# Flamingo block on 8 cores: the maximum as a row of the stack, a new order of the queues, sums over ScalarE's products on TensorE

## The chip, the cores and the metric

The kernel runs on 8 cores of one Trainium2 chip. Each core takes 4 of the 32 sequences and works alone; there is no traffic between cores. The metric is the device time in microseconds of the slowest core. A core has five engines with a queue each: TensorE (PE), VectorE (DVE), ScalarE (ACT), GpSimd (POOL) and SyncE (SP), which here only issues DMAs. An engine runs its queue strictly in order and waits on semaphores, so the order written for each engine is part of the kernel.

## The reference

For each sequence (128 tokens, width 128) four residual blocks follow one another, each on the layer-normed x:

```
x += tanh(g_xattn[0]) * causal_softmax_attention(ln(x), ctx, ctx)     # 16 heads of 8
x += tanh(g_ffn[0])   * mixture(ln(x))     # 20 experts, the two best by softmax gate, y += g_e * (x @ We_e + be_e)
x += tanh(g_xattn[1]) * causal_linear_attention(ln(x), ctx, ctx)      # feature elu + 1, 16 heads of 8
x += tanh(g_ffn[1])   * sign_mlp(ln(x))    # weights +1/-1, 256 -> 512 -> 512 -> 128, relu
```

All is fp32. The kernel keeps that precision on fp16 matmuls by splitting a value into a high and a low fp16 part and adding the products.

## The kernel before, in words

A core holds 4 sequences (`NB`), in two halves of 2 (`HB`). The order in each engine's queue is written out by hand at the end of each engine's function, as a list of calls of small helpers; nothing plans it. A helper of one name can exist on several engines (`maxima` on TensorE and VectorE). `keep_warm` and `keep_clock` issue matmuls whose result nobody reads.

**Stacks.** Queries and keys of a head, 8 rows, are stacked with their low parts and a mask in quadrants of 32 partitions (`Qst`, `Kst`): rows 0 to 2 of each group of four are parts, row 3 (`PARTS`) is the mask, which comes by DMA. DMAs on SP's queue write the parts (`stack`), after which SP issues the load of `We` (the experts, 1280 KB) and others.

**Softmax attention.** Per sequence b there are 16 heads in 4 places, taken two places (a pair) at a time. TensorE's `maxima(b, pair)` writes the masked scores to S0 and S1; VectorE's `maxima(b)` reduces each to negated maxima, in fp16. TensorE's `maxima_turned(b)` transposes these to M0, ScalarE's `maxima_turned(b)` copies them to `mT` (L297). TensorE's `scores(b, pair)` writes the transposed scores to S2 and S3 (L1032) and adds the negated maxima with 8 matmuls that pick a row of `mT` by a column of `sel` (L1039). ScalarE takes exponentials (L305), GpSimd zeroes what is not causal (`causal`, L507), and TensorE's `weigh_values` adds values and denominators (L1058) to P0 for half 0 and P1 for half 1. VectorE's `attention_out(h)` takes a reciprocal and a product for a half (L687, L688). `project_out`, `attention_added` finish the block. In TensorE's list `scores` of a sequence stand ahead of `weigh_values` of the one before. GpSimd's and ScalarE's lists carry the preparation of the experts between the exponentials: `experts_high` scales a quad of experts in place (L292) and casts it (L293), after waiting for `We`; `experts_low` subtracts (L513).

**Mixture.** `transposes(1, h)`, `mixture_input`, `gate_hidden`, `gate_logits` and VectorE's `gate(h, part)` give the gates. The products with all 20 experts, in quads, go to banks that VectorE consumes (`for_vector`, then `mix`, L763: X += gate * product) or that ScalarE consumes (`for_scalar`, then `scaled_products`, L341: MIX = gate * product). GpSimd's `fold` adds the four experts of a MIX tile, and successive tiles, with L530, L531 and L534. VectorE's `mixed(h)` adds the gated bias from P[h] (L775) and two folded tiles (L778).

**Linear attention and MLP.** VectorE and ScalarE form the query features (`queries1_min`, `_exp`, `_phi`, `_high`, `_low`), SP stacks them, TensorE's `linear_scores` multiplies with stacked values, VectorE masks one place of each pair (L807) and ScalarE copies the other, which GpSimd masks; `weigh_keys` and `linear_out` (L812) follow. Denominators need the running key sums: `linear_key_sums` (L986, into M1), copied by ScalarE's `key_sums`. In TensorE's list both halves' queries stand ahead of the first `linear_scores`. The MLP's weights are unpacked by `mlp_outer_weights` (VectorE, L825 to L828) and `mlp_hidden_weights` (ScalarE).

## Time and profile before

| | us |
|---|---|
| median of 3 runs (lowest to highest) | 123.0 (121.41 to 125.01) |
| profiled execution, its own time | 122.9 |
| span of the slowest core (5) | 121.2 |
| spans of the 8 cores | 115.5 to 121.2 |
| busy on core 5: PE / DVE / ACT / POOL | 102.2 / 80.4 / 57.5 / 52.6 |

The profiled execution's own time holds a little that lies outside the span from the first to the last instruction. A busy share is an average over the four blocks; what an engine costs is read in the stage where it is waited for. A busy TensorE says little, since the fillers count as busy and a matmul at half the clock is busy twice as long. The granted clock is given as a share of full speed: 1.00 is 2.4 GHz, 0.50 is 1.2 GHz.

### The profile page before, as it was taken

The numbers are of one execution on the slowest core, as the hardware profiler recorded it, in microseconds if no ns is written. First come the engines' busy times: TensorE is split into PE (matmuls) and PEld (weight loads), VectorE is DVE, ScalarE is ACT, GpSimd is POOL, SyncE is SP. The second block draws the span as 40 slices with busy tenths as digits, with TensorE's granted clock in tenths as the row PEclk, the third lists the DMA queues.
The fourth block names the chain that finished last, engine by engine and source line by source line (L and its number), as shares of the span: only waits on it lengthen the run. The fifth ranks groups of instructions, "written<-read, shape, count | busy, mean of one in ns | idle before, by whom it ended". The sixth has DMA issues, their size and how long they took to land.

```text
span 121.2 us, 2767 instructions; the slowest of 8 cores (115.5 to 121.2 us)
## 1 busy us (share of the span) xinstructions
PE 102.2 (84%) x1066; PEld 60.5 (50%) x1066; DVE 80.4 (66%) x215; ACT 57.5 (47%) x136; POOL 52.6 (43%) x105
## 2 busy tenths in 40 slices
PE   5899996866998996999389999998979785897981
PEld 1166464636766765453142334444433543695960
DVE  4354079690077763499999576996788978947541
ACT  0444600547748448399569287502125933413330
POOL 7755560745629546006305739560507914420000
PEclk9999999555589999999965799999999999999997
DMA  2893322990000000000000000000101000000001
GB/s 67 195 268 96 101 86 60 308 345 9 5 3 5 3 5 0 0 5 0 0 0 0 0 0 0 0 0 5 46 22 41 24 5 0 0 5 0 9 34 43
DMA packets 5048, 5.44 MB, mean 45 GB/s; under 512 B 748, under 2 KB 4588, under 8 KB 4908
## 3 DMA queue, kind: packets, MB, share of 16 engines
q1 hardware_dynamic: 4508, 4.34, 12.2%
q10 hardware_dynamic: 528, 0.93, 2.5%
q8 instruction: 8, 0.13, 0.4%
q14 instruction: 4, 0.03, 0.1%
HBM read 3.44 MB, written 0.26 MB: 31 GB/s over the span
## 4 chain that ended last, share of the span: by engine, by line
PE 38%; DVE 22%; DMA 12%; ACT 10%; issue 8%; POOL 5%; SPq 2%; DVEq 0%; POOLq 0%
DMA We<-in_We 8%; PE P L1058 4%; DMA WA<-in_wa 4%; PE P L1160 3%; DVE xn L634 3%; DVE rden L687 3%; PE S L1191 3%; ACT MIX L341 3%; POOL rstd L469 2%; PE S L1039 2%; PE S L1086 2%; DVE X L763 2%; PE M L1066 2%; PE M L940 2%; PE P L1129 2%
## 5 line engine op out<-in xcount | busy, mean ns | idle before, releaser
L682 DVE TENSOR_REDUCE negmax<-S 128x4 f16<-128x512 f32 x16 | 10.3, 681 | 9.4 <-PE S L1010 9.4
L1124 PE MATMUL M<-WH,XH 128*128 128x512 f16 x65 | 14.9, 380 | 0.0
L507 POOL TENSOR_SCALAR_AFFINE_SELECT EX<-EX 128x512 f32<-128x512 f32 x16 | 10.2, 663 | 8.7 <-ACT EX L305 8.7
L341 ACT ACTIVATE MIX<-S,gates 128x128 f32<-128x128 f32 x40 | 11.1, 377 | 3.6 <-PE S L1088 3.5
L305 ACT ACTIVATE EX<-S 128x512 f32<-128x512 f32 x16 | 8.7, 595 | 8.5 <-PE S L1039 8.5
L469 POOL TENSOR_TENSOR rstd<-veps,halfneg 128x2 f32<-128x2 f32 x8 | 5.7, 714 | 14.8 <-DVE veps L629 14.7
L763 DVE SCALAR_TENSOR_TENSOR X<-S,gates,X 128x128 f32<-128x128 f32 x28 | 9.2, 344 | 3.1 <-PE S L1088 2.8
L634 DVE TENSOR_SCALAR xn<-X,mv,rstd 128x128 f32<-128x128 f32 x16 | 7.7, 524 | 4.3 <-POOL rstd L469 4.3
L513 POOL TENSOR_TENSOR WL<-We,WH 128x512 f16<-128x512 f32 x5 | 5.9, 1175 | 10.2 <-ACT WH L293 10.2
L530 POOL TENSOR_TENSOR MIX<-MIX 128x512 f32<-128x512 f32 x5 | 6.3, 1267 | 8.8 <-ACT MIX L341 8.7
L1124 PEld LDWEIGHTS M<-WH,XH 128*128 128x128 f16 x65 | 6.1, 98 | 7.3 <-issue 0.3
L1129 PE MATMUL P<-still 128*128 128x512 bf16 x19 | 7.8, 533 | 1.5 <-DVE still L844 1.5
L1039 PE MATMUL S<-mT,sel 128*128 128x128 f16 x64 | 6.2, 254 | 2.5 <-ACT mT L297 2.5
L1086 PE MATMUL S<-WH,XH 128*128 128x512 f16 x17 | 7.1, 420 | 1.4 <-DVE X L763 1.1
L1087 PE MATMUL S<-WL,XH 128*128 128x512 f16 x17 | 7.2, 424 | 0.0
L1058 PE MATMUL P<-EX,Vpad 128*32 128x128 f32 x128 | 7.1, 296 | 0.0
L1088 PE MATMUL S<-WH,XL 128*128 128x512 f16 x17 | 7.1, 416 | 0.0
L1058 PE MATMUL P<-EX,OnesPad 128*32 128x128 f32 x128 | 6.9, 291 | 0.0
L1039 PEld LDWEIGHTS S<-mT,sel 128*128 128x128 f16 x64 | 4.6, 114 | 3.9 <-ACT mT L297 3.3
L544 POOL TENSOR_SCALAR_AFFINE_SELECT EX<-EX 128x512 f32<-128x512 f32 x8 | 4.9, 636 | 1.9 <-ACT EX L364 1.8
L954 PE MATMUL M<-idf,xn 128*128 128x128 f32 x12 | 2.5, 292 | 3.6 <-DVE xn L634 3.6
L364 ACT COPY EX<-S 128x512 f32<-128x512 f32 x8 | 4.4, 588 | 2.3 <-PE S L1146 2.2
(221 smaller groups left out, 227.6 us busy)
## 6 DMA issues: line engine op xcount, KB each, us to landing
We<-in_We SPq DMA_DIRECT2D x1, 1280.0 KB, 9.9
Qst<-QS SPq DMA_DIRECT2D x12, 64.0 KB, 1.9
kbits<-in_kbits SPq DMA_DIRECT2D x1, 448.0 KB, 7.6
WB<-in_wb ACTq DMA_DIRECT2D x1, 400.0 KB, 7.2
Kst<-KS SPq DMA_DIRECT2D x6, 64.0 KB, 1.9
Vst<-VS SPq DMA_DIRECT2D x3, 128.0 KB, 8.0
X<-in_x SPq DMA_DIRECT2D x2, 128.0 KB, 4.0
ctxT<-in_ctxT ACTq DMA_DIRECT2D x2, 128.0 KB, 4.2
```

The lines of the kernel that those rows point to most:

```text
L305: A.activation(EX[n % (2 * PLACES)][:, :, :].rearrange("s q t -> s (q t)"), AB[i % 2][:, :], ACT.Exp)\
L341: last = A.activation(MIX[SFIRST[h] + k][:, j, e * D:(e + 1) * D], AB[j][:, e * D:(e + 1) * D], ACT.Identity, scale=gates4[:, HB * h + j, ...
L469: g.tensor_tensor(rstd[:, half], veps[:, half], halfneg[:, half], ALU.pow).then_inc(S["ln_rstd"], 1)
L507: g.affine_select(out=ex[:, :, :], in_=ex[:, :, :], compare_op=ALU.is_ge, fill=0.0, base=0, pattern=[[0, QUADS], [1, T]], channel_multipli ...
L634: last = v.tensor_scalar(xn[:, b, :], X[:, b, :], mv[:, b, 0:1], rstd[:, b:b + 1], ALU.subtract, ALU.mult)
L682: vb.later(v.tensor_reduce(negmax[:, b, i, 0:QUADS], VB[i % 2][:, :].rearrange("t (q s) -> t q s", q=QUADS), AX.X, ALU.max, negate=True))
L763: ins = v.scalar_tensor_tensor(X[:, b, :], XP[n % len(XP)][:, e * D:(e + 1) * D], gates4[:, b, x:x + 1], X[:, b, :], ALU.mult, ALU.add)
L1039: last = mm(AB[i % 2][:, cols(q)], sel[:, k:k + 1].broadcast_to([128, T]), mT[:, b, :], start=False, stop=q == QUADS - 1)
L1058: last = mm(P[h][quad(q), at:at + T], lhs, EX[n % (2 * PLACES)][:, q, :], start=(j, part, i) == (0, 0, 0), stop=(j, part, i) == (HB - 1, 1 ...
L1086: mm(ps[:, :], XH[:, cols(b)], high, start=True, stop=False)
L1124: mm(M0[:, :], XH[:, cols(0)], WH[:, 0:EQ, :].rearrange("d e n -> d (e n)"), start=True, stop=True)
L1129: mm(ps[:, :], still[:, 0:128], still[:, :], start=True, stop=True)
```

## The change

- **The maximum as a stack row.** Row `MAXROW` = 19 of each quadrant of `Kst` holds 1 from the mask's DMA. The negated maxima go into column 19 of `negmax`; TensorE copies the queries' stack of a sequence to M0 through the identity and adds the turned maxima, and ScalarE copies M0 back over `Qst` (`maxima_placed`). `scores` then needs no `sel` matmuls and waits for the placing at its start. `sel`, `sel32`, their DMA, the cast and `mT` go.
- **Weighing.** `weigh_values` accumulates one sequence at a time (P0 for even, P1 for odd sequences, the second half of a sequence pair in the other columns), and `attention_out` works per sequence. In TensorE's list `weigh_values(b - 1)` now stands ahead of `scores(b)`.
- **Experts.** `experts_high` is one instruction (scale and cast); `experts_low` on GpSimd scales `We` in place and then subtracts. Both are issued later in their queues; `linear_key_sums` writes S1 and stands behind the attention.
- **Mixture.** `fold` goes. TensorE's new `folded(h, k, j)` adds the four experts of a MIX tile to P[h] with four fp32 matmuls against the identity, on top of the gated bias, 40 matmuls in all; `mixed(h)` is one add. X2T and XH are both made from M0.
- **Order.** All lists up to the linear attention are new; half 0's linear scores stand ahead of half 1's linear queries. Fillers: 9 more `keep_warm` in the first sequence, 4 fewer later; `keep_clock` 31 instead of 65. `mlp_outer_weights` on VectorE moves from between two `maxima` to behind `moments(3, 0)`. On ScalarE's DMA queue the load of `WB` goes ahead of the masks.

```diff
         span = slice(EQ * k, EQ * k + EQ)
-        step(A.activation(We[:, span, :], We[:, span, :], ACT.Copy, scale=SCALE1))
-        A.copy(WH[:, span, :], We[:, span, :]).then_inc(S["we_high"], 1)
-
-    def maxima_turned(b):
+        A.activation(WH[:, span, :], We[:, span, :], ACT.Copy, scale=SCALE1).then_inc(S["we_high"], 1)
+
+    def maxima_placed(b):
         act.wait_ge(S["mT_ps"], b + 1)
-        A.copy(mT[:, b, :], M0[:, cols(b)]).then_inc(S["mT_ready"], 1)
+        A.copy(Qst[:, :, cols(b)], M0[:, :].rearrange("r (q t) -> r q t", q=QUADS)).then_inc(S["mT_ready"], 1)
...
     values_placed()
     turned(0, 1, S1)
+    queries_high(1)
     values1_high()
-    queries_high(1)
     gate_factors()
-    maxima_turned(0)
+    maxima_placed(0)
     exponentials(0, 0)
     keys1_exp()
     exponentials(0, 1)
+    maxima_placed(1)
+    exponentials(1, 0)
     experts_high(0)
-    maxima_turned(1)
-    exponentials(1, 0)
-    experts_high(1)
-    experts_high(2)
     exponentials(1, 1)
     keys1_placed()
-    maxima_turned(2)
-    key_sums()
+    maxima_placed(2)
     exponentials(2, 0)
+    experts_high(1)
     exponentials(2, 1)
-    maxima_turned(3)
+    maxima_placed(3)
     exponentials(3, 0)
     exponentials(3, 1)
     load_table(ACT.Gelu, 1)
+    experts_high(2)
+    key_sums()
     mixture_input(0)
     gate_gelu(0)
     load_table(ACT.Exp, 2)
-    experts_high(3)
     gate_exp(0)
     load_table(ACT.Gelu, 3)
+    experts_high(3)
+    scaled_products(0, 0, 0)
+    scaled_products(0, 0, 1)
+    gates_turned(0)
     experts_high(4)
-    scaled_products(0, 0, 0)
+    scaled_products(0, 1, 0)
     mixture_input(1)
     gate_gelu(1)
     load_table(ACT.Exp, 4)
-    scaled_products(0, 0, 1)
-    gates_turned(0)
     gate_exp(1)
-    for k in range(1, SQUADS[0]):
-        for j in range(HB):
-            scaled_products(0, k, j)
-    for j in range(HB):
-        scaled_products(1, 0, j)
+    scaled_products(0, 1, 1)
+    scaled_products(0, 2, 0)
+    scaled_products(0, 2, 1)
+    scaled_products(1, 0, 0)
     gates_turned(1)
-    for j in range(HB):
-        scaled_products(1, 1, j)
     turned(2, 0, M0)
+    scaled_products(1, 0, 1)
     queries1_exp(0)
+    scaled_products(1, 1, 0)
     queries1_high(0)
-    turned(2, 1, M0)
-    queries1_exp(1)
-    queries1_high(1)
+    scaled_products(1, 1, 1)
+    mlp_hidden_weights()
     linear_scores(0, 0)
     linear_scores(0, 1)
     linear_scores(1, 0)
     linear_scores(1, 1)
-    mlp_hidden_weights()
+    turned(2, 1, M0)
+    queries1_exp(1)
+    queries1_high(1)
     linear_scores(2, 0)
     linear_scores(2, 1)
...
         pool.wait_ge(S["we_high"], k + 1)
         span = slice(EQ * k, EQ * k + EQ)
+        step(g.tensor_scalar(We[:, span, :], We[:, span, :], SCALE1, None, ALU.mult))
         g.tensor_tensor(WL[:, span, :], We[:, span, :], WH[:, span, :], ALU.subtract).then_inc(S["we_low"], 1)
...
-    def fold(h, k):
...
     ranks()
-    residual(bo0, "bo_ready", 1, "xb_ready")
     causal(0, 0)
     causal(0, 1)
+    causal(1, 0)
+    causal(1, 1)
     experts_low(0)
-    causal(1, 0)
+    causal(2, 0)
+    residual(bo0, "bo_ready", 1, "xb_ready")
+    causal(2, 1)
     experts_low(1)
-    causal(1, 1)
-    experts_low(2)
-    causal(2, 0)
-    causal(2, 1)
     causal(3, 0)
     causal(3, 1)
     inverse_deviation(1, 0)
+    pool.wait_ge(S["normed"], HALVES + 1)
+    experts_low(2)
     experts_low(3)
     inverse_deviation(1, 1)
+    pool.wait_ge(S["normed"], 2 * HALVES)
     experts_low(4)
-    for k in range(SQUADS[0]):
-        fold(0, k)
-    fold(1, 0)
     inverse_deviation(2, 0)
-    fold(1, 1)
+    denominators(0)
+    residual1(0)
     inverse_deviation(2, 1)
-    for h in range(HALVES):
-        denominators(h)
     for b in range(HB):
         for pair in range(2):
             linear_masked(b, pair)
-    for h in range(HALVES):
-        residual1(h)
+    denominators(1)
+    residual1(1)
...
-    def maxima(b):
-        for i in range(PLACES):
+    def maxima(b, pair):
+        for i in (2 * pair, 2 * pair + 1):
             n = PLACES * b + i
             dve.wait_ge(S["max_ps"], n + 1)
             if n == 0:
                 dve.wait_ge(S["pads_ready"], 1)
-            vb.later(v.tensor_reduce(negmax[:, b, i, 0:QUADS], VB[i % 2][:, :].rearrange("t (q s) -> t q s", q=QUADS),
+            vb.later(v.tensor_reduce(negmax[:, b % 2, :, i, MAXROW], VB[i % 2][:, :].rearrange("t (q s) -> t q s", q=QUADS),
                                      AX.X, ALU.max, negate=True))
-    def attention_out(h):
-        dve.wait_ge(S["pv_done"], PLACES * HB * (h + 1))
-        step(v.reciprocal(rden[:, hcols(h)], P[h][:, HW:W]))
-        v.tensor_tensor(On[:, hcols(h)], P[h][:, 0:HW], rden[:, hcols(h)], ALU.mult).then_inc(S["o_ready"], 1)
+    def attention_out(b):
+        k, j = divmod(b, HB)
+        dve.wait_ge(S["pv_done"], PLACES * (b + 1))
+        step(v.reciprocal(rden[:, cols(b)], P[j][:, k * HW + T:k * HW + 2 * T]))
+        v.tensor_tensor(On[:, cols(b)], P[j][:, k * HW:k * HW + T], rden[:, cols(b)], ALU.mult).then_inc(S["o_ready"], 1)
...
     keys_low(1)
+    maxima(0, 0)
     queries_low(1)
+    maxima(0, 1)
     values1_low()
-    maxima(0)
+    maxima(1, 0)
     keys1_min()
+    maxima(1, 1)
     output_prepared()
-    maxima(1)
+    maxima(2, 0)
     keys1_phi()
-    rest_prepared()
-    maxima(2)
-    mlp_outer_weights()
-    maxima(3)
+    maxima(2, 1)
     attention_out(0)
+    maxima(3, 0)
+    maxima(3, 1)
+    attention_out(1)
     attention_added(0)
     moments(1, 0)
+    rest_prepared()
     normalise(1, 0)
-    attention_out(1)
+    attention_out(2)
     mixture_input_low(0)
+    attention_out(3)
+    attention_added(1)
     gate(0, 0)
-    attention_added(1)
+    gate(0, 1)
     moments(1, 1)
-    gate(0, 1)
+    mix(0, 0, 4)
     normalise(1, 1)
-    mix(0, 0, 4)
+    mix(0, 4, 7)
     mixture_input_low(1)
-    mix(0, 4, 10)
+    mix(0, 7, 10)
     gate(1, 0)
     gate(1, 1)
-    mix(1, 0, 8)
     mixed(0)
     moments(2, 0)
-    mix(1, 8, 11)
+    mix(1, 0, 4)
     normalise(2, 0)
+    mix(1, 4, 7)
+    queries1_min(0)
+    mix(1, 7, 9)
+    queries1_phi(0)
+    mix(1, 9, 11)
+    queries1_low(0)
     mix(1, 11, 14)
-    queries1_min(0)
     mixed(1)
-    queries1_phi(0)
     moments(2, 1)
-    queries1_low(0)
+    linear_scores(0, 0)
+    linear_scores(0, 1)
     normalise(2, 1)
+    linear_scores(1, 0)
+    linear_scores(1, 1)
+    queries1_min(1)
     reciprocals(0)
-    queries1_min(1)
     queries1_phi(1)
     queries1_low(1)
-    linear_scores(0, 0)
-    linear_scores(0, 1)
-    linear_scores(1, 0)
-    linear_scores(1, 1)
-    reciprocals(1)
     linear_out(0)
     linear_added(0)
     moments(3, 0)
+    mlp_outer_weights()
     linear_scores(2, 0)
     normalise(3, 0)
     linear_scores(2, 1)
     mlp_input_low(0)
     linear_scores(3, 0)
     linear_scores(3, 1)
+    reciprocals(1)
...
-        mm(M0[:, cols(b)], negmax[:, b, :, :].rearrange("t i c -> t (i c)"), idh[:, :], start=True, stop=True)\
-            .then_inc(S["mT_ps"], 1)
+        mm(M0[:, :], idh[:, :], Qst[:, :, cols(b)], start=True, stop=False)
+        for q in range(QUADS):
+            last = mm(M0[:, cols(q)], negmax[:, b % 2, q, :, :].rearrange("t i c -> t (i c)"), idh[:, :],
+                      start=False, stop=q == QUADS - 1)
+        last.then_inc(S["mT_ps"], 1)
...
+        if pair == 0:
+            pe.wait_ge(S["mT_ready"], b + 1)
         for q in range(QUADS):
             for i in pairs:
-                mm(AB[i % 2][:, cols(q)], Kst[quad(i), q, cols(b)], Qst[quad(i), q, cols(b)],
-                   start=q == 0, stop=False, tile_position=(QROWS * i, 0))
-        if pair == 0:
-            pe.wait_ge(S["mT_ready"], b + 1)
-        for i in pairs:
-            for q in range(QUADS):
-                k = QUADS * i + q
-                last = mm(AB[i % 2][:, cols(q)], sel[:, k:k + 1].broadcast_to([128, T]), mT[:, b, :],
-                          start=False, stop=q == QUADS - 1)
-            last.then_inc(S["exp_ps"], 1)
+                last = mm(AB[i % 2][:, cols(q)], Kst[quad(i), q, cols(b)], Qst[quad(i), q, cols(b)],
+                          start=q == 0, stop=q == QUADS - 1, tile_position=(QROWS * i, 0))
+                if q == QUADS - 1:
+                    last.then_inc(S["exp_ps"], 1)
     def weigh_values(b, i):
-        h, j = divmod(b, HB)
+        k, j = divmod(b, HB)
         n = PLACES * b + i
         pe.wait_ge(S["masked"], n + 1)
...
     def gated_bias(h):
         pe.wait_ge(S["gT_ready"], h + 1)
-        mm(P[h][:, 0:HW], gT[:, h, :], be_diag, start=True, stop=True).then_inc(S["bias_ps"], 1)
+        mm(P[h][:, 0:HW], gT[:, h, :], be_diag, start=True, stop=False)
+
+    def folded(h, k, j):
+
+        pe.wait_ge(S["ab_free"], MAXES + (SFIRST[h] + k) * HB + j + 1)
+        end = (k, j) == (SQUADS[h] - 1, HB - 1)
+        for x in range(EQ):
+            last = mm(P[h][:, cols(j)], idf[:, :], MIX[SFIRST[h] + k][:, j, x * D:(x + 1) * D], start=False, stop=end and x == EQ - 1)
+        if end:
+            last.then_inc(S["bias_ps"], 1)
...
     linear_keys()
     maxima(0, 1)
+    keep_warm(M1, 4)
+    maxima_turned(0)
+    maxima(1, 0)
+    keep_warm(M1, 2)
+    scores(0, 0)
+    maxima(1, 1)
+    keep_warm(M1, 3)
+    scores(0, 1)
     output_bias()
-    for b in range(NB):
+    for b in range(1, NB):
         for pair in range(2):
             if b + 1 < NB:
                 maxima(b + 1, pair)
             if pair == 0:
                 maxima_turned(b)
+            weigh_values(b - 1, 2 * pair)
+            weigh_values(b - 1, 2 * pair + 1)
+            if (b, pair) == (HB + 1, 1):
+                pe.wait_ge(S["wo_ready"], 1)
+                project_out(0, "o_ready", HB, Wo0, M1, "y_ps")
             scores(b, pair)
-            if (b, pair) == (1, 0):
-                linear_key_sums()
-            if b >= 1:
-                weigh_values(b - 1, 2 * pair)
-                weigh_values(b - 1, 2 * pair + 1)
-            if (b, pair) == (HB + 1, 0):
-                pe.wait_ge(S["wo_ready"], 1)
-                pe.wait_ge(S["z_ready"], 1)
-                project_out(0, "o_ready", Wo0, M1, "y_ps")
+    for i in range(PLACES):
+        weigh_values(NB - 1, i)
+    linear_key_sums()
     pe.wait_ge(S["mT_ready"], NB)
-    weigh_values(NB - 1, 0)
-    weigh_values(NB - 1, 1)
     transposes(1, 0, M0)
-    weigh_values(NB - 1, 2)
-    weigh_values(NB - 1, 3)
-    keep_warm(AB[0], 3)
+    keep_warm(AB[0], 2)
     gate_hidden(0)
-    keep_warm(AB[0], 2)
+    project_out(1, "o_ready", NB, Wo0, M1, "y_ps")
     gate_logits(0)
-    project_out(1, "o_ready", Wo0, M1, "y_ps")
     for_vector(0, 0, 0)
+    for_scalar(0, 0, 0)
     for_vector(0, 0, 1)
-    for j in range(HB):
-        for_scalar(0, 0, j)
+    for_scalar(0, 0, 1)
     for_vector(0, 1, 0)
-    keep_warm(M0, 5)
+    keep_warm(M0, 4)
     gates_turned(0)
+    for_vector(0, 1, 1)
     transposes(1, 1, M0)
-    for_vector(0, 1, 1)
+    for_scalar(0, 1, 0)
+    for_scalar(0, 1, 1)
     gate_hidden(1)
+    gated_bias(0)
+    folded(0, 0, 0)
+    folded(0, 0, 1)
     gate_logits(1)
-    for j in range(HB):
-        for_scalar(0, 1, j)
-    gated_bias(0)
     for_vector(1, 0, 0)
+    for_scalar(0, 2, 0)
+    folded(0, 1, 0)
     for_vector(1, 0, 1)
-    for j in range(HB):
-        for_scalar(0, 2, j)
+    for_scalar(0, 2, 1)
+    folded(0, 1, 1)
     for_vector(1, 1, 0)
-    for j in range(HB):
-        for_scalar(1, 0, j)
+    for_scalar(1, 0, 0)
+    folded(0, 2, 0)
+    for_scalar(1, 0, 1)
+    folded(0, 2, 1)
+    gates_turned(1)
     for_vector(1, 1, 1)
-    gates_turned(1)
+    for_scalar(1, 1, 0)
+    transposes(2, 0, M0)
+    gated_bias(1)
+    folded(1, 0, 0)
     for_vector(1, 2, 0)
-    for j in range(HB):
-        for_scalar(1, 1, j)
+    pe.wait_ge(S["rest_ready"], 1)
+    linear_queries(0)
+    for_scalar(1, 1, 1)
+    folded(1, 0, 1)
     for_vector(1, 2, 1)
-    gated_bias(1)
-    pe.wait_ge(S["rest_ready"], 1)
-    keep_clock(20)
-    transposes(2, 0, M0)
-    linear_queries(0)
-    keep_clock(24)
-    transposes(2, 1, M0)
-    linear_queries(1)
-    keep_clock(8)
+    folded(1, 1, 0)
+    folded(1, 1, 1)
+    keep_clock(3)
     linear_scores(0, 0)
     linear_scores(0, 1)
-    keep_clock(5)
+    keep_clock(4)
     linear_scores(1, 0)
     linear_scores(1, 1)
+    transposes(2, 1, M0)
     weigh_keys(0)
+    linear_queries(1)
     weigh_keys(1)
-    project_out(0, "o1_ready", Wo1, Y1[0], "y1_ps")
+    project_out(0, "o1_ready", 1, Wo1, Y1[0], "y1_ps")
+    keep_clock(16)
     linear_scores(2, 0)
     linear_scores(2, 1)
```

## Rows read from the trace of the kernel before

**Rows 1.** Cores: span from first to last instruction, mean granted clock.

```profile
core 3: 115.5 us, clock 0.964
...
core 5: 121.2 us, clock 0.909
```

**Rows 2.** The page's part 2, core 5: TensorE's granted clock in 40 slices of 3.03 us.

```profile
PEclk9999999555589999999965799999999999999997
```

**Rows 3.** Windows of 1 us, core 5: length, busy PE, PEld, DVE, ACT, POOL, clock, DMA.

```profile
19.00:20.00 1.00, 0.31 (x8) 0.25 (x8) 1.00 (x2) 0.00 (x0) 0.00 (x0) 1.00 0.00 0
20.00:21.00 1.00, 1.00 (x23) 0.61 (x20) 0.96 (x5) 0.27 (x1) 0.06 (x1) 0.80 0.75 162
...
59.00:60.00 1.00, 0.20 (x2) 0.00 (x0) 0.96 (x4) 0.73 (x2) 0.00 (x0) 1.00 0.00 0
...
61.00:62.00 1.00, 0.68 (x3) 0.14 (x2) 1.00 (x5) 0.28 (x1) 0.00 (x0) 0.78 0.00 0
```

**Rows 4.** Timeline, core 5, attention: start, us, engine, line, operation, idle before it.

```profile
14.97 0.40 PE L1005 MATMUL S<-Kst,Qst 32*128 32x128 f16 x8
...
26.93 0.63 ACT L292 ACTIVATE We<-We 128x512 f32<-128x512 f32 x1 [1.60 <-DMA We<-in_We]
...
28.11 0.26 ACT L297 CAST mT<-M 128x128 f16<-128x128 f32 x1
...
48.56 0.44 PE L954 MATMUL M<-idf,xn 128*128 128x128 f32 x2 [1.20 <-DVE xn L634]
```

**Rows 5.** Groups of instructions, attention: count, busy us, mean ns, idle before.

```profile
L682 DVE TENSOR_REDUCE negmax<-S 128x4 f16<-128x512 f32 x16 | 10.3, 681 | 9.4 <-PE S L1010 9.4
...
L507 POOL TENSOR_SCALAR_AFFINE_SELECT EX<-EX 128x512 f32<-128x512 f32 x16 | 10.2, 663 | 8.7 <-ACT EX L305 8.7
...
L305 ACT ACTIVATE EX<-S 128x512 f32<-128x512 f32 x16 | 8.7, 595 | 8.5 <-PE S L1039 8.5
...
L687 DVE RECIPROCAL rden<-P 128x256 f32<-128x256 f32 x2 | 3.5, 1757 | 2.2 <-PE P L1058 2.2
```

**Rows 6.** The chain that ended last, core 5: start, us, what.

```profile
10.83 0.89 PE S L945 x8
...
28.43 1.04 PE S L1039 x8
...
31.28 1.87 PE P L1058 x32
...
37.42 0.62 PE S L1039 x8
38.04 1.01 PE P L1058 x32
```

**Rows 7.** Timeline, core 5: first mix, last add of the mixture, `linear_out(1)`.

```profile
58.63 0.34 DVE L763 SCALAR_TENSOR_TENSOR X<-S,gates,X 128x128 f32<-128x128 f32 x1
...
83.70 0.88 DVE L778 TENSOR_TENSOR X<-X,MIX 128x256 f32<-128x256 f32 x2
...
105.51 0.42 DVE L812 TENSOR_TENSOR On<-P,rden 128x256 f32<-128x256 f32 x1 [0.22 <-PE P L1160]
```

**Rows 8.** Timeline, core 5: first matmuls of two products that follow one another.

```profile
69.14 0.38 PE L1086 MATMUL S<-WH,XH 128*128 128x512 f16 x1
...
69.79 0.38 PE L1086 MATMUL S<-WH,XH 128*128 128x512 f16 x1
```

**Rows 9.** Groups of instructions on GpSimd in the mixture.

```profile
L530 POOL TENSOR_TENSOR MIX<-MIX 128x512 f32<-128x512 f32 x5 | 6.3, 1267 | 8.8 <-ACT MIX L341 8.7
L513 POOL TENSOR_TENSOR WL<-We,WH 128x512 f16<-128x512 f32 x5 | 5.9, 1175 | 10.2 <-ACT WH L293 10.2
...
L531 POOL TENSOR_TENSOR MIX<-MIX 128x256 f32<-128x256 f32 x5 | 3.7, 739 | 0.4
```

**Rows 10.** VectorE: group and tile view of L778 (ns min/median/max), timeline of the MLP weights.

```profile
L778 DVE TENSOR_TENSOR X<-X,MIX 128x256 f32<-128x256 f32 x4 | 2.7, 677 | 0.1
...
L778 DVE TENSOR_TENSOR X<-X,MIX x4: 424/626/1031, 75.0 to 84.2; 128x256 f32<-128x256 f32 x4
...
35.23 0.41 DVE L826 TENSOR_SCALAR w<-kbits 128x512 f16<-128x512 uint8 x1
...
36.72 0.61 DVE L828 TENSOR_SCALAR w<-w,sg 128x512 f16<-128x512 f16 x1
```

90 lines of the change are left out of this document (35 added, 55 removed).

## The prediction

> **What bounds the kernel now.** I read the cores first [rows 1]: core 5 ends last, 121.2 us at a mean clock of 0.909, while core 3, at 0.964, ends 5.7 us earlier with the same work. The row of granted clock [rows 2] says why: slices 8 to 11 of core 5, about 21 to 33 us, stand at half (1.2 GHz), and slices 21 to 23, 61 to 70 us, lie partly there. The windows [rows 3] show what went ahead of each fall: TensorE is busy 0.31 of the microsecond from 19 on, and the clock falls in the next one; it is busy 0.20 of the one from 59 on, and 61 to 62 is the first low one there. Then the attention: its first maxima run at 14.97, and `transposes(1, 0)`, which opens the mixture of experts, at 48.56 [rows 4]. In those 33.6 us VectorE is busy 10.3 with maxima, ScalarE 8.7 with exponentials, GpSimd 10.2 with masks [rows 5], so no engine is full; the stage is a chain of hand-overs with two faults in it. ScalarE sits behind the load of `We` until 26.93, so the turned maxima of sequence 1 are copied only at 28.11 [rows 4]. And at 1.2 GHz a pair of `weigh_values` takes 1.87 us instead of 1.01, the eight `sel` matmuls 1.04 instead of 0.62 [rows 6]. VectorE starts the mixing at 58.63 and ends it at 84.58 (83.70 + 0.88), and `linear_out(1)` runs at 105.51 [rows 7]; from there to the end is one chain of MLP work that the change leaves alone.
>
> I rebuild core 5 by the new queues at full clock, one stage after another, and compare each with its length now. The sum is made against the profiled execution: 122.9 us, of which 1.7 lie outside its span of 121.2. The median of the runs is 123.0, so nothing is shifted.
>
> **Attention, 33.6 now.** Gone are the 64 `sel` matmuls (0.62 a pair of heads, eight pairs) and the copy of mT. Added per sequence: one matmul of 512 columns, 0.22 by the spacing of the products (0.65 for three [rows 8]), four of 128 columns, a quarter of that each, and ScalarE's copy of 128x512 into the stack, which I price like the exponential of that size, 0.60 [rows 5]. So the link from maximum to exponential is about 0.2 longer, four times over. No row shows a maximum that travels in the stack; the bounds are no change, if it hides under the scores of the pair before, and 0.6 longer each, 2.4 in all; I take 0.2 each, as the removed matmuls stood in the same link.
> Nine bf16 fillers stand where TensorE idled at 18 to 20. The prologue for sequence 0 ends about 24.0, as now, for the reduces set it (two at 0.68 a pair, and the matmuls for the next pair between them). Then six turns of maxima, two `weigh_values` (1.01), scores: 2.4, 2.0, 3.3, 2.0, 2.1 and 2.4. The least is TensorE's own work, about 2.0; the long one waits for `keys1_placed` and the placing on ScalarE, behind a reciprocal on VectorE (128x128 now, so half of 1.76 [rows 5]). `experts_high(0)` still waits for `We`, issued 1 us later because `queries_low(1)` now follows `maxima(0, 0)` and SP sends `We` behind its stack; it lands near 28.0, one pair further on, and holds up `exponentials(1, 1)` by 0.3, at most 1.5. That is 38.2; the last exponentials 1.1, the last masks 1.2 (two at 0.66), the last values 0.5: 41.0. The key sums, moved to here, take 0.9 (four fp32 matmuls, 0.89 [rows 6]). `transposes(1, 0)` runs at 42.0: **-6.6 us**.
> ScalarE's work per expert quad halves, hidden. GpSimd gets a scaling per quad instead. Its cost lies between half of the two-input subtraction of that size and the whole of it, 0.59 to 1.18 [rows 9]; with one input I take 0.8. Two of them stand ahead of masks and are in the sum; at 1.18 they would add 0.4 each.
>
> **To the start of the mixing, 10.07 now.** `normalise(1, 0)` waits for GpSimd, which gives 1/sigma only behind the last mask, and `attention_out(2)` and `(3)` stand behind it on VectorE with 1.15 each. From 42.0: X2T 42.9, hidden 43.6, `attention_out(3)` 44.9, projection 45.6, logits 46.2, both parts of `gate(0)` 49.3, `moments(1, 1)` 50.2: 8.2 long, **-1.9 us**.
>
> **Mixing, 25.95 now.** Gone: GpSimd's ten adds, 6.3 + 3.7 us [rows 9], and VectorE's four, 2.7 us [rows 10]. In their place stand 40 fp32 matmuls of 128x128, 8.9 us by the row of four at 0.89 [rows 6]. TensorE's list from 46.2 on: 20 products at 0.65 [rows 8], 13.0; the folds, 8.9; transposes, turned gates, biases, hidden, logits, the first linear query and fillers, 5.7; 27.6 in all. I find two waits: 1.0 for the first bank of `mix(0, 0, 4)`, and 2.4 for product n = 7, because VectorE has `mixed(0)` ahead of `mix(1, ...)` and half 0's folds end only at 65.8, while the gates of half 1 are ready at 60.7. VectorE idles 5 us there. The last fold ends at 77.1, the last `mix` at 78.0, `mixed(1)` at 78.5: 28.3 long, **+2.3 us**. Half 0 is through 10 us earlier than now, but the stage as a whole is bound by TensorE and longer. The 44 fillers that stood around the linear queries lay in waits and are worth nothing themselves.
>
> **Linear attention, 20.93 now** (84.58 to 105.51). The scores of half 0 no longer wait for the queries of half 1. But VectorE serves both chains: moments, eight masked copies priced as the reduces of that size (0.68), two reciprocals of 1.76 [rows 5], normalisations, residual steps, and new in this place `mlp_outer_weights`, 2.1 us (35.23 to 37.33 [rows 10]), which now lies in an idle stretch of the attention. Walking its queue: scores of sequences 0 and 1 79.8 to 84, `queries1_low(1)` 88.3, `linear_out(0)` 88.8, MLP weights to 93.0, scores of sequence 2 from 93.4, `reciprocals(1)` 98.2 to 99.95, two `relu_low`, `linear_out(1)` starts at 101.3: 22.8 long, **+1.9 us**. The 16 fillers ahead of the scores of sequence 2 cost nothing as long as VectorE is the later one; if it is not, up to 3.4 (16 at 0.22).
>
> **Sum:** 121.2 - 6.6 - 1.9 + 2.3 + 1.9 = 116.9, say 117.0, plus 1.7 = **118.7 us**.
>
> VectorE's 128x256 adds take 0.42 to 1.03 beside GpSimd's [rows 10]. With the folds gone I took the short values. The Trainium skill (GPSIMD Engine Reference, Specifications) says that the two engines share their SBUF interfaces when a VectorE instruction has two SBUF inputs; the trace agrees. By that rule the scalings added on GpSimd would keep some values long, and the sum would be perhaps 0.5 higher.
>
> **Rivals.**
> *The attention's clock falls as now* (0.16). For: TensorE still waits between groups, and the groups are small. Against: both idle stretches ahead of today's fall get fillers. At half clock a turn takes about 3.7 instead of 2.4 (the ratios of [rows 6]); 13 us at half, today's length [rows 2], hold 3.5 turns: +4.5, 123.2. [...]
> *A short fall in the mixing* (0.14). 7.5 us at half, as now, but on an engine that is the bound: +3.8, 122.5.
> *A mixing that TensorE runs mostly at 1.2 GHz* (0.12), the slower end. Each microsecond at half adds half of one; from 13.6 us at half on, the kernel passes 125.5, and with all folds and half 1's products at half (17 us) it is 127. For: the folds make TensorE the bound where VectorE was. Against: in both dips of [rows 2] the clock came back while the engine was full.
> *A shorter tail* (0.12). If the scores of half 0 fill VectorE's waits wholly, 22.8 becomes the 18.6 of its own work: 114.5. Against: minimum, exponential, phi, high and low of half 1 still hand over one by one.
> *The change does not take away the wait for `We`*: it stays 1.5 instead of 0.3, 1.2 more, inside the range.
>
> **Numbers.** My own forecast has 0.46. The range is 114.0 to 124.0: down to the shorter tail, up over either single fall. A measurement of this kernel tells about 2% from no change: 120.5 and 125.5. Faster: 0.42 of the forecast's 0.46, and the shorter tail: 0.54. Same: the single falls and the rest of the forecast, 0.33. Slower: 0.13, the mixing at 1.2 GHz and both falls together.
>
> **What would show it.** `transposes(1, 0)` at 42 on core 5 and no half clock before it; mixing from 50; TensorE over 90% busy up to 77; `mixed(0)` near 66 with VectorE idle ahead of it; `mixed(1)` at 78 to 79; `linear_out(1)` near 101. I am wrong if four fold matmuls take other than 0.89, if the mixing at full clock is not near 28 us, or if `mixed(1)` to `linear_out(1)` falls under 21.

## The result and the profile after

The changed kernel takes 127.97 us (median of 4 runs, 127.71 to 128.59), the kernel before 122.22 in the same comparison (4 runs, 121.41 to 125.01). The ratio is 1.0508, with a 95% interval of 1.0421 to 1.0595. I had forecast 118.7 and a range of 114.0 to 124.0, so both number and sign are wrong. In some executions one die is slower as a whole, at a lower granted clock; the ratios leave those out, but several profiles read below are of such executions, and their cores are compared by the clock that each shows.

The profiled execution took 128.59 us. First the cores, then two rows of the page (40 slices of core 4's span, 3.17 us each, busy share and granted clock in tenths):

```profile
core 0: 123.2 us, clock 0.945
...
core 3: 119.9 us, clock 0.972
core 4: 126.8 us, clock 0.919
core 5: 123.2 us, clock 0.945
core 6: 121.6 us, clock 0.972
...
PE   5869987997966959488999199987819999398981
PEclk9999999999996899999999955899975699959999
```

Against [rows 2] the half clock of about 21 to 33 us is gone, as forecast. Falls stand elsewhere (slices counted from 0): 12 and 13, 23 to 25, 29 to 31, and 35. The busy row reads 1 in slice 22 and 1 in slice 29: TensorE stood still ahead of the second and third. The cores lie 6.9 us apart, by how many falls each has and how long they last, and the slowest one is the time.

The chain of waits of core 4 (start, us, engine, what, line) shows the second and third fall:

```profile
62.64 0.89 PE P L1115 x8
...
69.48 0.43 DVE X L758
...
71.62 0.88 DVE X L746 x3
72.54 0.39 PE S L1073
72.93 0.22 PE S L1074
73.15 0.36 PE S L1075
73.51 0.43 PE S L1073
...
76.36 2.00 PE P L1115 x8
...
91.12 1.67 DVE rden L777
...
94.33 0.42 DVE On L789
94.79 1.23 PE M L1053 x4
96.02 5.68 PE M L1122 x16
101.70 0.34 PE S L1144 x15
```

The matmuls of a product start 0.22 us apart at full clock (72.93 to 73.15), and from 73.51 on 0.43 apart: half clock, behind an idle TensorE. The 16 fillers (L1122) that I had costed at "nothing, up to 3.4" take 5.68 and stand on the chain: the linear scores of sequence 2 (L1144) wait for them. On core 5, the core of my sum, the timeline has (in brackets the idle time before and its releaser):

```profile
70.62 0.42 DVE L758 TENSOR_TENSOR X<-X,P 128x256 f32<-128x256 f32 x1 [5.10 <-PE P L1115]
73.69 0.61 PE L1073 MATMUL S<-WH,XH 128*128 128x512 f16 x1 [3.00 <-DVE X L746]
94.15 1.23 PE L1053 MATMUL M<-WB,On 128*128 128x128 f32 x4 [3.18 <-DVE On L789]
95.17 4.62 PE L1122 MATMUL M<-WH,XH 128*128 128x512 f16 x16
99.72 0.42 PE L1144 MATMUL S<-Qst,Vst 32*128 32x128 f16 x16
```

The mean granted clock of a window, by core, shows behind which waits the clock fell:

| window, after | wait ahead of it | cores under 1.00 |
|---|---|---|
| 14 to 36 us | (many short ones) | none |
| 36 to 42 | 1.69 us, masks of sequence 3 | 4 (0.72 to 0.77) |
| 46 to 52 | 2.30 or 2.31 on cores 1, 2, 5 and 6, 1.31 on the others, `project_out(1)` of the softmax attention | 1 (core 5, 0.50) |
| 53 to 60 | 1.78 or 1.79 on seven cores, a product | none |
| 72 to 80 | 2.99 to 3.00, product n = 7 | 7 (0.57 to 0.79) |
| 94 to 102 | 3.17 to 3.18, `project_out(0)` | 7 (0.60 to 0.88), core 3 earlier |
| 111 to 114 | 1.96, last projection | 1 (core 4, 0.50) |

So a wait of 3 us brought the fall on nearly every core of this execution, and waits of 1.3 to 2.3 us on some cores and not on others. Two windows with the same wait of 3 us ahead, of core 3 and of core 4 (length, busy time of TensorE and of the others, granted clock, DMA share, GB/s):

```profile
72.00:80.00 8.00, 7.73 (x47) 5.32 (x46) 5.74 (x21) 4.60 (x16) 1.54 (x3) 1.00 0.02 6
72.00:80.00 8.00, 7.46 (x23) 4.49 (x24) 2.81 (x11) 1.41 (x5) 0.00 (x0) 0.57 0.00 0
```

VectorE's 5 us of idle and TensorE's wait for product n = 7 are where I had put them (2.4 forecast, 3.00 measured). What I had not priced is what follows each idle: matmuls of a product of 0.61 instead of 0.38, a projection of 1.23 instead of 0.71. Two groups of the page:

```profile
L509 POOL TENSOR_SCALAR We<-We 128x512 f32<-128x512 f32 x5 | 7.5, 1499 | 7.3 <-ACT WH L290 5.9
L1115 PE MATMUL P<-MIX,idf 128*128 128x128 f32 x80 | 11.7, 295 | 0.3 <-ACT MIX L338 0.3
```

GpSimd's scaling of an expert quad takes 1.50 us, where I took 0.8 between bounds of 0.59 and 1.18. Behind each scaling stands GpSimd's subtraction (L510), and VectorE's subtraction L685 meets it. On core 5:

```profile
42.52 1.50 POOL L509 TENSOR_SCALAR We<-We 128x512 f32<-128x512 f32 x1 [0.72 <-DVE xn L615]
...
44.10 1.15 POOL L510 TENSOR_TENSOR WL<-We,WH 128x512 f16<-128x512 f32 x1
44.11 1.42 DVE L685 TENSOR_TENSOR XL<-X2T,XH 128x256 f16<-128x256 f32 x1 [0.49 <-ACT XH L308]
...
46.78 1.22 PE L1053 MATMUL M<-WA,On 128*128 128x128 f32 x4 [2.30 <-DVE On L670]
```

and on core 4, where L685 starts as that subtraction ends:

```profile
43.75 1.15 POOL L510 TENSOR_TENSOR WL<-We,WH 128x512 f16<-128x512 f32 x1
...
44.90 0.42 DVE L685 TENSOR_TENSOR XL<-X2T,XH 128x256 f16<-128x256 f32 x1 [1.62 <-ACT XH L308]
```

The 1.42 comes where the two subtractions start within 0.02 us of one another (cores 1, 2, 5 and 6); the scaling had ended by then, and what it did was to put the subtraction there.

Stage ends, all in us from the start of the span (the forecast is for core 5; [rows 4, 7] have before):

| | forecast | after, core 6 | after, core 5 | after, core 4 |
|---|---|---|---|---|
| `transposes(1, 0)` | 42.0 | 41.7 | 42.7 | 43.5 |
| mixing starts | 50.2 | 51.4 | 53.4 | 52.2 |
| `mixed(0)` | 65.8 | 68.6 | 70.6 | 69.5 |
| `mixed(1)` ends | 78.5 | 83.0 | 84.8 | 85.4 |
| `linear_out(1)` | 101.3 | 106.0 | 107.6 | 109.5 |
| span | 117.0 | 121.6 | 123.2 | 126.8 |

### The profile page after: what moved, and what is told of

Read it like the earlier page. It is cut to its first block, busy times and chain, and to the rows that moved or that the text cites. A ratio compares the mean times of both kernels' runs of the same rounds, so it can differ in the third digit from the quotient of the medians.

```text
span 126.8 us, 2758 instructions; the slowest of 8 cores (119.9 to 126.8 us)
## 1 busy us (share of the span) xinstructions
PE 101.4 (80%) x1066; PEld 64.1 (51%) x1069; DVE 75.7 (60%) x215; ACT 55.3 (44%) x131; POOL 49.4 (39%) x98
## 4 chain that ended last, share of the span: by engine, by line
PE 49%; DVE 21%; POOL 11%; ACT 6%; DMA 6%; issue 4%; SPq 1%; DVEq 0%
PE P L1115 6%; DMA WA<-in_wa 6%; PE M L1122 4%; PE P L1045 4%; DVE X L746 4%; POOL We L509 4%; POOL EX L503 3%; PE S L1189 3%; POOL WL L510 3%; PE M L1189 3%; DVE rden L777 3%; PE M L1053 2%; DVE xn L615 2%; DVE negmax L663 2%; DVE EX L784 2%
## 5 line engine op out<-in xcount | busy, mean ns | idle before, releaser
L467 POOL TENSOR_TENSOR rstd<-veps,halfneg 128x2 f32<-128x2 f32 x8 | 5.8, 728 | 22.8 <-DVE veps L610 22.7
L503 POOL TENSOR_SCALAR_AFFINE_SELECT EX<-EX 128x512 f32<-128x512 f32 x16 | 9.7, 633 | 7.2 <-ACT EX L302 7.2
L1115 PEld LDWEIGHTS P<-MIX,idf 128*128 128x128 f32 x80 | 10.8, 205 | 2.5 <-issue 1.0
L1115 PE MATMUL P<-MIX,idf 128*128 128x128 f32 x80 | 11.7, 295 | 0.3 <-ACT MIX L338 0.3
L509 POOL TENSOR_SCALAR We<-We 128x512 f32<-128x512 f32 x5 | 7.5, 1499 | 7.3 <-ACT WH L290 5.9
L1122 PE MATMUL M<-WH,XH 128*128 128x512 f16 x31 | 9.6, 467 | 0.0
L615 DVE TENSOR_SCALAR xn<-X,mv,rstd 128x128 f32<-128x128 f32 x16 | 5.9, 412 | 3.7 <-POOL rstd L467 3.6
L1127 PE MATMUL P<-still 128*128 128x512 bf16 x19 | 6.9, 480 | 1.5 <-DVE still L821 1.5
L527 POOL TENSOR_SCALAR_AFFINE_SELECT EX<-EX 128x512 f32<-128x512 f32 x8 | 4.9, 636 | 6.0 <-ACT EX L361 5.9
L784 DVE TENSOR_TENSOR EX<-S,triT 128x512 f32<-128x512 f32 x8 | 5.2, 682 | 3.2 <-PE S L1144 3.2
L544 POOL TENSOR_TENSOR rden<-phiQ,zT 128x256 f32<-128x256 f32 x2 | 1.5, 736 | 14.3 <-DVE phiQ L767 14.3
L1053 PE MATMUL M<-WB,On 128*128 128x128 f32 x8 | 1.9, 381 | 5.1 <-DVE On L789 5.1
## 6 DMA issues: line engine op xcount, KB each, us to landing
Vst<-VS SPq DMA_DIRECT2D x3, 128.0 KB, 6.3
X<-in_x SPq DMA_DIRECT2D x2, 128.0 KB, 4.1
ctxT<-in_ctxT ACTq DMA_DIRECT2D x2, 128.0 KB, 3.6
```

The costliest lines, as they stand in the source:

```text
L503: g.affine_select(out=ex[:, :, :], in_=ex[:, :, :], compare_op=ALU.is_ge, fill=0.0, base=0, pattern=[[0, QUADS], [1, T]], channel_multipli ...
L509: step(g.tensor_scalar(We[:, span, :], We[:, span, :], SCALE1, None, ALU.mult))
L615: last = v.tensor_scalar(xn[:, b, :], X[:, b, :], mv[:, b, 0:1], rstd[:, b:b + 1], ALU.subtract, ALU.mult)
L784: vb.later(v.tensor_tensor(EX[PLACES * (b % 2) + 2 * pair][:, :, :], VB[pair][:, :].rearrange("s (q t) -> s q t", q=QUADS), triT[:, :].uns ...
L1115: last = mm(P[h][:, cols(j)], idf[:, :], MIX[SFIRST[h] + k][:, j, x * D:(x + 1) * D], start=False, stop=end and x == EQ - 1)
L1122: mm(M0[:, :], XH[:, cols(0)], WH[:, 0:EQ, :].rearrange("d e n -> d (e n)"), start=True, stop=True)
```

## The experiments

My theory after the result: two orders in the queues leave TensorE idle for 3 us, the clock falls behind both, and the fillers of one stand where they hold the next work. The rivals: the fold matmuls, the maximum in the stack, the scalings. Ratios are to the kernel before in the same comparison, with 95% intervals; a kernel is built on the changed one unless said otherwise.

**VectorE's order in the mixture** (`e2_mixorder`):

```diff
+            mix(1, 0, 6)
             mixed(0)
             moments(2, 0)
-            mix(1, 0, 4)
+            mix(1, 6, 7)
             normalise(2, 0)
-            mix(1, 4, 7)
```

> Changed kernel with one move on VectorE: mix(1, 0, 6) ahead of mixed(0) instead of behind it. Theory ORDER: TensorE's wait of 3.0 us at 70.7 and the half clock from 73 to 78 behind it go, the mixing shortens by 4 to 5 us, time about 123.5. Theory FOLDS: TensorE is the bound anyway, only part of the 3.0 us comes back: 126 to 127.

Measured: 124.44 us, ratio 1.0276 [1.0084, 1.0468]. The idle before n = 7 is gone on all cores, and one of 1.55 us stands before the transposes. The fall near 96 us is still there. The mixing, from its start to the end of `mixed(1)`, takes 28.5 us on cores 4 and 5, which keep full clock through it. In the changed kernel it takes 29.9 on core 3, which kept full clock behind the 3.00 us too, and 31.6 on core 6, which did not. So the order of VectorE costs about 3 us there: 1.4 for the wait and 1.6 for the clock behind it (3.3 on core 4, where the mixing took 33.2).

**The fillers of the linear attention moved** (`e3_fillers`):

```diff
             weigh_keys(1)
+            keep_clock(13)
             project_out(0, "o1_ready", 1, Wo1, Y1[0], "y1_ps")
-            keep_clock(16)
+            keep_clock(3)
```

> Changed kernel with 13 of the 16 fillers ahead of linear_scores(2, 0) put ahead of project_out(0), into the 3.2 us in which TensorE idles. Theory CLOCK (the idle stretch lowers the clock, and 16 fillers then take 4.6 to 5.7 us instead of 3.4 and hold up linear_scores(2, 0)): granted clock stays at 1.00 from 95 to 100, linear_scores(2, 0) 3 to 4 us earlier, time 2 to 3 lower, about 125.5. Theory VECTOR (VectorE is the bound of the linear attention, as predicted): no change within 1, 127 to 128.

Measured: 122.61 us, ratio 1.0071 [0.9948, 1.0194], off the changed kernel's by 4.4 points with intervals well apart, and about twice the gain that I had expected. On core 1 `mixed(1)` ends alike in both (83.0 and 82.9), the scores of sequence 2 start at 94.5 instead of 98.1, and the second `linear_out` follows the first by 10.9 us instead of 14.1.

**Clock or queue?** The move does two things: it fills the idle stretch, and it clears the queue ahead of the scores. Two kernels take them apart. `e8_nofill` has no `keep_clock(16)` and nothing in its place (queue cleared, idle kept):

```diff
             project_out(0, "o1_ready", 1, Wo1, Y1[0], "y1_ps")
-            keep_clock(16)
```

> Changed kernel without the 16 fillers around project_out(0), none moved. The run with 13 of them moved gave 122.6 against 128.0. Theory QUEUE (fillers stand ahead of linear_scores(2, 0) in TensorE's queue, at half clock 4.6 us of them): the same gain without any, 122 to 123. Theory CLOCK (the fillers in the idle stretch are what counts, since they keep the clock): without them the clock falls as in the changed kernel and stays low through the scores, 124.5 to 126.

Measured: 125.83 us (124.37 to 127.04, 6 runs); too few of them compare for a ratio. TensorE stays at half behind the idle, and the eight fillers behind the scores take 3.56 us on core 5 instead of 1.90. `e12_addfill` adds `keep_clock(13)` ahead of the projection and keeps all 16 behind it (idle filled, queue kept):

```diff
+            keep_clock(13)
             project_out(0, "o1_ready", 1, Wo1, Y1[0], "y1_ps")
             keep_clock(16)
```

> The changed kernel with 13 fillers added ahead of project_out(0), in the stretch where TensorE idles 3.2 us, and all 16 behind it kept. It is the fourth corner beside the changed kernel (idle, 16 behind: 128.0), no fillers (idle, none behind: 125.8) and 13 moved ahead (no idle, 3 behind: 122.6). If the clock is what costs, the idle filled brings most of the gain although the scores of sequence 2 still stand behind 16 fillers: project_out(0) 0.71 instead of 1.23, the 16 in 3.4 to 3.6 us instead of 4.6 to 5.7, linear scores (2, 0) some 1.5 us earlier than in the changed kernel and 2.5 later than with 13 moved, time 124 to 125.5. If the place in the queue is what costs, the time stays within 0.7 of 128.

Measured: 126.2 us, ratio 1.0179 [0.9993, 1.0366]. Core 5's timeline, to be read against the one of after above:

```profile
90.22 2.98 PE L1122 MATMUL M<-WH,XH 128*128 128x512 f16 x13
93.47 0.71 PE L1053 MATMUL M<-WB,On 128*128 128x128 f32 x4 [0.28 <-DVE On L789]
94.02 3.62 PE L1122 MATMUL M<-WH,XH 128*128 128x512 f16 x16
97.57 0.42 PE L1144 MATMUL S<-Qst,Vst 32*128 32x128 f16 x16
```

The idle is 0.28 instead of 3.18, the projection 0.71 instead of 1.23, the same 16 fillers 3.62 instead of 4.62. Between 91 and 100 us all eight cores stand at 1.00 in this kernel and in `e3_fillers`, and all eight at 0.62 to 0.81 in `e8_nofill`. Core 1, in us after the end of `mixed(1)`:

| | idle | fillers behind | scores of sequence 2 | last L789 |
|---|---|---|---|---|
| after | yes | 16 | 15.2 | 23.0 |
| `e12_addfill` | filled | 16 | 13.5 | 21.4 |
| `e8_nofill` | yes | 0 | 11.6 | 21.1 |
| `e3_fillers` | filled | 3 | 11.7 | 19.9 |

On this core the clock alone gives about 1.7 of the 3.1 us and the queue alone about 1.9; together they are about 0.5 under their sum. For the kernel's time the shares are not settled. By the ratios filling the idle gives 3.3 of the 4.4 points, and clearing the queue after that another 1.1, with intervals that overlap; by the medians (128.0, 126.2, 122.6) it is 1.8 and 3.6 us. The second step holds something else too: behind the last projection's wait of 1.96 us all eight cores of `e12_addfill` show a fall (102 to 113 us), one core of after, and none of `e3_fillers`. What is shown is that thirteen matmuls of no use, put in a wait, make this kernel faster. The median of 126.2 missed the upper end that I had given by 0.7; that comparison's kernel before was slower too (123.63), and the durations came out as the clock theory has them.

**Both orders** (`e9_order_fill`, the two diffs above together):

> Both moves that gained alone: mix(1, 0, 6) ahead of mixed(0) (128.0 to 124.4) and 13 fillers ahead of project_out(0) (128.0 to 122.6). If they act on separate stretches (mixing; linear attention): 128.0 - 3.5 - 5.4 = 119. If the second gain comes partly from the fall in the mixing that the first removes: 121.

Measured: 121.2 us, ratio 0.9871 [0.9778, 0.9964]. By the ratios the two nearly add (2.3 and 4.4 points alone, 6.4 together); by the medians they don't (3.5 and 5.4 us alone, 6.8 together), and the time is that of my second case, 121. The intervals allow both. With these two placements mended the change is no longer slower than the kernel before.

**The folds on TensorE.** `e5_nofold` leaves out 32 of the 40 tile sums, so that its output lacks those products:

```diff
-                for x in range(EQ):
+                for x in range(EQ if end else 0):
                     last = mm(P[h][:, cols(j)], idf[:, :], MIX[...]...)
```

> Changed kernel with 32 of the 40 fold matmuls left out (their tiles are not added to the output), all waits kept: what the matmuls cost. Theory FOLDS: nearly all of their 7.1 us of TensorE comes back, 121 to 122. Theory ORDER: in half 0 five folds of 0.89 stand ahead of mixed(0), so that 4.4 come back there and less than 1 in half 1: about 123.5.

Measured: 122.15 us, ratio 1.0003 [0.9911, 1.0094], nearer to the time of the folds theory (121 to 122) than to that of the order (123.5). `mixed(0)` starts at 64.5 and `mixed(1)` ends at 77.8 (core 7), for 68.6 and 83.0 (core 6 of after). That is 5 us with the work left out, and part of it is clock: the mixing takes 26.3 us there, for 31.6 on core 6 and 29.9 on core 3, which kept its clock. Whether GpSimd does the work for less is another question. `e1b_gpfold` gives the sums back to GpSimd and VectorE, as before. (A first form, `e1_gpfold`, with `fold(1, 0)` ahead of `inverse_deviation(2, 0)` as in the kernel before, gives no result: it deadlocks. That fold waits for a product that ScalarE makes only behind `turned(2, 0, M0)`, and this waits for that very 1/sigma.)

```diff
# GpSimd; TensorE's folded(...) go, VectorE's mixed(h) adds the last two as before
             experts_low(4)
+            for k in range(SQUADS[0]):
+                fold(0, k)
             inverse_deviation(2, 0)
+            fold(1, 0)
+            fold(1, 1)
             denominators(0)
```

> Changed kernel with the sums given back to GpSimd (`fold`, two more adds in `mixed`; fold(1, 0) stands behind inverse_deviation(2, 0)), all else as changed. Theory FOLDS (8.9 us of fp32 matmuls bound the mixing): first mix to mixed(1), 31.6 us now, falls to 26 or less, time about 123 against 128.0. Theory ORDER (mixed(0) stands ahead of mix(1) on VectorE and waits whoever adds): the wait only changes its releaser, time 126 or more.

Measured: 128.77 us, ratio 1.0607 [1.0483, 1.0731]. On core 1 `mixed(0)` starts 3 us earlier (65.7), but with its two more adds it ends only 1.8 earlier (67.3 for 69.1), and `mixed(1)` ends as late as ever (82 to 84 on the eight cores). The theory that moving the sums from GpSimd to TensorE made the change slower falls.

**The maximum in the stack** (`e6_row`): the kernel before with this part of the change alone.

> Kernel before with the first part of the change alone: the maximum as a row of the stack, order of all queues as before. The part by itself: 64 matmuls less, a copy of 128x512 instead of 128x128 four times. If the shorter list of TensorE counts, 1 to 2 below the kernel before (121 to 122 become 120); if the longer link from maximum to exponential counts, up to 2.4 above; predicted within 1 of it.

Measured: 122.97 us, ratio 1.0101 [0.9971, 1.023]: no difference that can be told. The bounds were no change and 2.4 us; the interval reaches 2.3 points, 2.8 us, and rules out neither.

**The scaling of `We`** (`e4_scale`):

```diff
# ScalarE, experts_high
-                A.activation(WH[:, span, :], We[:, span, :], ACT.Copy, scale=SCALE1)...
+                step(A.activation(We[:, span, :], We[:, span, :], ACT.Copy, scale=SCALE1))
+                A.copy(WH[:, span, :], We[:, span, :])...
# GpSimd, experts_low
-                step(g.tensor_scalar(We[:, span, :], We[:, span, :], SCALE1, None, ALU.mult))
```

> The changed kernel with ScalarE scaling We in place and then casting it, as the kernel before does; GpSimd keeps only its subtraction. Everything else is as changed. SCALING theory: the five scalings of 1.50 us each on GpSimd, which I had priced at 0.8, stand ahead of the masks of sequences 2 and 3 and of 1/sigma for half 1, so transposes(1, 0) come about 1.5 to 3 us earlier (near 41 where the changed kernel has 41.7 to 43.5) and the mixing starts 2 to 3 us earlier; the time falls by 1.5 to 3 us, to 125 to 126.5, since the order of the mixture and the low clock stay. Rival COVERED: the masks wait for TensorE's scores anyway, and ScalarE's extra 0.6 us per quad takes the gain back: transposes(1, 0) within 0.5 us of the changed kernel, time 127.5 to 128.5.

Measured: 127.51 us, ratio 1.039 [1.0166, 1.0614], which can't be told from the changed kernel's, and the time is in the range that I had given the rival (127.5 to 128.5). The stages can be told: from the first reduce to `transposes(1, 0)` 26.4 us (core 4) instead of 27.8 (core 6 of after), from there to the mixing 9.0 instead of 9.7. GpSimd's timeline of after's core 6, where a scaling and a subtraction stand ahead of the four masks of sequence 3:

```profile
34.98 1.50 POOL L509 TENSOR_SCALAR We<-We 128x512 f32<-128x512 f32 x1
36.56 1.15 POOL L510 TENSOR_TENSOR WL<-We,WH 128x512 f16<-128x512 f32 x1
37.67 2.40 POOL L503 TENSOR_SCALAR_AFFINE_SELECT EX<-EX 128x512 f32<-128x512 f32 x4
```

and of core 4 of `e4_scale`, where the last masks wait only for ScalarE:

```profile
35.18 1.17 POOL L510 TENSOR_TENSOR WL<-We,WH 128x512 f16<-128x512 f32 x1
36.30 1.23 POOL L504 TENSOR_SCALAR_AFFINE_SELECT EX<-EX 128x512 f32<-128x512 f32 x2
37.83 1.22 POOL L504 TENSOR_SCALAR_AFFINE_SELECT EX<-EX 128x512 f32<-128x512 f32 x2 [0.31 <-ACT EX L303]
```

The 1.69 us of TensorE ahead of those masks go too, and with them the fall: from 14 to 41 us all eight cores stand at 1.00 here, where in the changed kernel four fell from 36 on. But a fall comes later: ahead of `project_out(1)` of the softmax attention TensorE waits 1.35 us on all eight cores, and five of them (0, 2, 4, 5 and 7) stand at half right behind, between 44 and 50 us. From the first reduce to the mixing it is 35.4 to 35.9 us by core, for 37.5 to 38.5 in the changed kernel, so about 2 us are gained on every core. The falls behind the two longer waits are still in this kernel, and its cores lie between 119.0 and 125.9 us: what the first 50 us give is lost in their scatter.

**All three repairs** (`e7_bcd`: both orders and the scaling):

> The three repairs together: mix(1, 0, 6) ahead of mixed(0), 13 of the 16 fillers ahead of project_out(0), and ScalarE scaling We in place. If what each gives adds up, 121.2 of the run with the first two becomes 118.5 to 119.7, which is the time I forecast for the change (118.7); then my forecast was wrong by three separate causes and by nothing else. If the mixture is bound by TensorE whatever the start, the earlier start is used up: 120.5 to 121.5.

Measured: **117.8 us** (117.26 to 118.19, 4 runs), ratio **0.9629** [0.9502, 0.9755]: faster than both kernels, and 0.7 under the range for an added-up gain. Two of its cores:

```profile
core 1: 113.5 us, clock 1.000
...
core 5: 114.6 us, clock 0.984
```

On core 5 `transposes(1, 0)` run at 40.8, the mixing from 49.8, `mixed(1)` ends at 78.9, `linear_out(1)` starts at 98.8. Three of TensorE's waits on core 5:

```profile
70.58 0.44 PE L940 MATMUL M<-idf,xn 128*128 128x128 f32 x2 [1.52 <-DVE xn L615]
...
88.32 0.71 PE L1053 MATMUL M<-WB,On 128*128 128x128 f32 x4 [0.27 <-DVE On L789]
...
90.50 0.52 PE L1144 MATMUL S<-Qst,Vst 32*128 32x128 f16 x16 [0.82 <-DMA Qst<-QS]
```

The scores now wait for the load of the query stack, no longer for fillers. Falls are left: four cores (0, 3, 6 and 7) behind the same 1.35 us, the two cores 4 and 5 behind 2.04 us at 51.7 and 51.5 (cores 1 and 2 waited as long and kept their clock), two (6 and 7) behind the 1.52, and core 3 behind the 1.96 ahead of its last projection.

**The sums on GpSimd again, now with the three repairs** (`e10_all_gpfold`):

> The three repairs together, and the sums over ScalarE's products back on GpSimd and VectorE, as the kernel before has them (no fold matmuls on TensorE). With mixed(0) ahead of mix(1, ...) this undoing moved nothing (128.8 against 128.0). FOLDS BOUND THE MIXTURE: now that VectorE's order does not hold TensorE, the 8.9 us of fold matmuls are what the stage waits for, and without them mixed(1) comes 2 to 4 us earlier than in the kernel with the three repairs; 116 to 118 us. Rival GPSIMD BOUND: the ten adds of GpSimd (about 10 us) and VectorE's four take the place of the matmuls and TensorE idles and loses its clock: the same time or up to 2 us more.

Measured: 122.52 us, ratio 1.0014 [0.9947, 1.008]. So with the orders mended the matmuls are *worth* 3.9 points over the adds of GpSimd. Half 0 is not through earlier: `mixed(0)` starts at 66.0 on core 5, but with its two more adds it ends at 67.3, as it does with the matmuls on core 1 of `e7_bcd` (67.3; 68.1 on core 5, behind a fall). What differs is what TensorE does meanwhile:

```profile
69.78 0.44 PE L964 MATMUL M<-idf,xn 128*128 128x128 f32 x2 [3.69 <-DVE xn L633]
70.14 1.10 PE L1132 MATMUL P<-WB,gT 64*128 64x256 f32 x2
71.18 0.61 PE L1097 MATMUL M<-WH,XH 128*128 128x512 f16 x1
...
79.10 0.52 PE L1159 MATMUL S<-Qst,Vst 32*128 32x128 f16 x16 [3.30 <-DMA Qst<-QS]
```

Windows of core 5 (stretch, its length, busy time of TensorE with its count, ..., granted clock, DMA share, GB/s), of `e10_all_gpfold`:

```profile
66.00:70.00 4.00, 0.31 (x3) 0.20 (x2) 3.24 (x12) 0.00 (x0) 0.70 (x1) 1.00 0.00 0
70.00:75.00 5.00, 4.98 (x16) 2.07 (x15) 1.47 (x6) 2.37 (x9) 1.99 (x2) 0.66 0.00 0
...
80.00:86.00 6.00, 4.36 (x54) 2.54 (x52) 4.47 (x12) 2.18 (x5) 4.30 (x7) 0.54 0.02 4
```

and of `e7_bcd`:

```profile
66.00:70.00 4.00, 3.05 (x19) 1.81 (x17) 1.92 (x9) 0.73 (x3) 0.69 (x1) 1.00 0.00 0
70.00:75.00 5.00, 4.42 (x27) 3.25 (x28) 1.67 (x6) 2.05 (x8) 0.00 (x0) 1.00 0.00 0
```

TensorE has no fold left to do while half 0 goes through moments and normalisation on VectorE and 1/sigma on GpSimd. It idles 3.69 us and runs at half behind that, and again behind 3.30. The mechanism is the rival's that I had named for this run; its size is not, 4.7 us more where I had given it up to 2. How much of the 4.7 us is clock and how much GpSimd's adds was not taken apart.

**More fillers where core 5 lost its start** (`e11_all_warm`, beside the three repairs):

```diff
             gate_hidden(0)
+            keep_warm(AB[0], 8)
             project_out(1, "o_ready", NB, Wo0, M1, "y_ps")
```

> The three repairs together, and eight more bf16 fillers of 512 columns between gate_hidden(0) and project_out(1), where TensorE waits 1.3 to 2.3 us for attention_out(3) and several cores show half clock right behind (43 to 48 us in the changed kernel). CLOCK theory: that dip goes on all cores, the mixing is 0.5 to 1.5 us shorter on the slowest core, 118 to 119.5. Rival: the dip is only moved by a few us, or the fillers (8 at 0.22, 1.7 us) hold the projection: the same time as without them or up to 0.8 more.

Measured: 118.64 us, ratio 0.9735 [0.942, 1.005]; the interval holds both theories. In its profile no core is under 1.00 from 43 to 48 us, but three (0, 4 and 7) fall between 50 and 60, as the rival has it: the dip moved. My expectation also says that several cores of the changed kernel are at half from 43 to 48; there it is core 5 alone (0.80). No gain is shown.

## Why the prediction was wrong, step by step

- **Attention, -6.6 us: 5.2 of it came on core 5.** `transposes(1, 0)` at 42.7 looks like the forecast 42.0, but the first maxima ran at 14.31 and not at 14.97, which is luck: the stage took 28.4 us for the 27.0 that I had summed, at full clock. Four other cores lost 1.1 to 1.5 us more in a fall that I did not have, behind the masks that the scalings hold, and got most of it back up to the mixing, since their L685 took 0.42. The rival of a clock that falls as before (0.16) did not come: 14 to 36 us stand at 1.00 on all cores. The Trainium skill (TensorE: Matmul & The Clock Gate, "A second HAM failure mode: psum-queue depth-cycling") tells of a kernel in which frequent small idles between groups of matmuls made the clock swing. The attention is full of them, and the trace does not agree for this stage (1.00 from 14 to 36 us on all eight cores). The falls that did come stand behind single waits.
- **Scaling at 0.8: mis-sized.** It takes 1.50, above my upper bound: I had bounded an operation of one input by the subtraction of two, 1.16 here, and no row excluded that the first is the slower. By the Trainium skill (GPSIMD Engine Reference, 4.1 Engine selection) GpSimd does one-input work at "roughly line-rate"; the trace does not agree, and the measurement decides. Taking it off GpSimd gives 1.4 us up to `transposes(1, 0)` and 0.7 up to the mixing, and takes the fall behind the masks from four cores. In `e7_bcd` these stages last 27.0 (13.74 to 40.78) and 9.0 on core 5, for the forecast 27.0 and 8.2.
- **Start of the mixing, 50.2: missed by 1.2 to 3.2.** Part is the scaling. On four cores `attention_out(3)` stood behind the 1.42 of L685, and TensorE waited 2.3 us before `project_out(1)` instead of 1.31; on one of the four, core 5, the clock fell too, for the 7 us from 46 to 53 (0.51). The neighbour of L685 is GpSimd's subtraction, which the kernel before has as well; the scaling ahead of it moved it there. Without the scaling (`e4_scale`) L685 takes 0.46 or 0.47 on all eight cores. I had cited the shared interfaces of VectorE and GpSimd (the Trainium skill, GPSIMD Engine Reference, Specifications) and judged them worth 0.5 over the whole kernel, by the scalings. L685 has two SBUF inputs, the case that the page names, and the trace agrees: 1.42 beside GpSimd's instruction, 0.42 behind it.
- **Fold matmuls at 0.89: right.** Four took 0.89 at full clock and 2.00 at half on core 4's chain (a fold matmul has two records, so four are x8).
- **Mixing, 28.3 long: too short even at full clock, and without a term for the clock.** It was 31.4 on core 5 and 33.2 on core 4; on core 3, which kept its clock, 29.9: 0.6 of that miss is the wait (3.00 for 2.4), and 1.0 stays open. The step that failed is the wait "of 2.4 for product n = 7": I found it, with its cause (VectorE takes `mixed(0)` first), and added its length alone. The clock behind it had no term, though [rows 3] of before show exactly such a fall behind an idle TensorE. On the cores that fell the clock cost 1.5 to 3.3 us more. With the orders and the scaling mended the same list of TensorE work takes 29.1 on core 5 and 28.3 on core 0; that this is the forecast number is chance, as the wait of 2.4 in the forecast is no longer there.
- **Linear attention, 22.8: the number came out on core 5, by wrong reasons.** "The 16 fillers cost nothing as long as VectorE is the later one": it was not. They held the scores for 4.62 us on core 5 and 5.68 on core 4, and I had never asked what TensorE does *ahead* of the projection, where it idled 3.18. In `e7_bcd` the stage takes 19.8 on core 5 (78.9 to 98.8): VectorE's queue lets go 3.0 us earlier than my walk had it.
- **"The 44 fillers ... are worth nothing themselves": not tested.** No run puts these 44 back. But as in the mixture, I counted fillers as time only, and not as clock, and `e12_addfill` shows of 13 others that they keep it.
- **The rivals.** I gave single falls 0.14 and 3.8 us, and two falls together a part of 0.13. The changed kernel had up to four on a core. And I summed one core: on core 3, the fastest, I am 2.9 us low (119.9 against 117.0), and 6.9 more are the way to the slowest of eight cores, each with its own falls.

With the three named causes mended the kernel runs at 117.8, beside a forecast of 118.7. That does not confirm the sum. On core 5 the span is 114.6 for the forecast 117.0: the first maxima run 1.2 us earlier and the linear attention is 3.0 shorter, the way to the mixing and the mixing are 0.8 us longer each; the slowest of eight cores then lies 1.4 us above core 5. What stays open: why of eight cores with the same wait some fall and others don't (core 3 of after waits 3.00 us at n = 7 and stays at 1.00), and why they stay at half for different lengths.

## What to carry to other kernels

When a queue is rewritten, list every wait that it leaves TensorE, and price each twice: its length, and the work behind it at half clock (on core 4 the granted clock from 72 to 80 us was 0.57, that is 6.9 of 8 us at 1.2 GHz behind 3.0 us of waiting). Put fillers in the wait, ahead of the instruction that waits, not behind it, where these held real work. Where a subtraction of VectorE meets an instruction of GpSimd, look at both starts: 0.02 us or 1.15 us between them made 1.42 or 0.42 here. Work "moved onto the bound engine" may be what keeps its clock: test it with the waits mended before taking it back. And where the time is the slowest of eight cores, a forecast for one core that keeps its clock needs a term for the spread.

## What the runs showed of the hardware

GpSimd's one-input multiplication of 128x512 f32 by a constant took 1.50 us, its two-input subtraction of the same size with an f16 result 1.16, and ScalarE's scaling of the same tile 0.63 (group of L290 in `e4_scale`). I had not expected so steep a price of one wait for the clock either, nor that it differs from core to core. By the mean granted clock of the stretch behind it: 1.7 us of waiting brought half clock on four of eight cores (after, 36 to 42 us) and on six (`e9_order_fill`); 1.5 us ahead of `transposes(2, 0)` on three (`e2_mixorder`), five (`e9_order_fill`) and two (`e7_bcd`), each from 70 to 80; 3.0 and 3.2 us in the changed kernel on seven and on all eight. The length of the wait alone does not decide: 1.35 us ahead of the softmax attention's `project_out(1)` brought it on five cores (`e4_scale`) and four (`e7_bcd`), while in the changed kernel 1.8 us on seven cores brought none, 2.3 us on four cores one, and 2.0 us on eight cores one. Even the 3.0 us ahead of n = 7 brought it on only five of the eight cores of `e12_addfill`.
